# Attention denominators taken with the queries on the partitions, the output projected by head and scaled as it is added, and fewer dummy products

### What is the reference?

```python
def decoder(x, ctx):                                  # x: 1024 x 128, ctx: 6404 x 96
    x = layernorm(x + linear_attention(x))            # L0
    # L0 cross attention: 8 heads of 64, all 6404 context rows are keys
    q, k, v = heads(x @ Wq), heads(ctx @ Wk), heads(ctx @ Wv)
    x = layernorm(x + concat(softmax(q @ k.T / 8) @ v) @ Wo + bo)
    x = layernorm(x + routed_experts(x) + shared_expert(x))
    x = layernorm(x + softmax_attention(x))           # L1
    # L1 cross attention, twice: key and value are both [kv, kv], kv 64 wide
    f = bitnet_linear(x, W_txt)
    for Wa in (W_att0, W_att1):
        kv = bitnet_linear(image, Wa)                 # image: made of ctx
        k = concat(kv, kv)
        f = f + 0.1 * softmax(f @ k.T / sqrt(128)) @ k
    h = relu(bitnet_linear(concat(f, mean(image)), W_f1))   # int8 scale: max over the whole tensor
    x = layernorm(x + bitnet_linear(h, W_f2))
    return layernorm(x + x + low_rank_experts(x))
```

### Which lines change?

The product with ones is turned round: `ACC` is now the stationary matrix, 128 queries at a time, and one column of ones moves, so that a half of L0 has its denominators as 8 columns (two heads, four tiles of 128 queries), and the reciprocal is taken of 128 x 8 elements instead of 128 x 512. In L0 `ON` is not scaled any more; it is projected for each head by itself (64 rows of the array), and VectorE adds each 128 x 128 product to `R` times the head's reciprocal. In the last half the two heads' products alternate and go to banks 6 and 7. In the L1 cross attention the reciprocals (128 x 4) are spread over a diagonal and a product with ones brings them back to the free axis, where `ON` is scaled as before; that is one product more per quarter. The dummy products go from 18 to 16 after the last half of L0, from 10 to 5 before the experts' output, and from 44 to 13 after the last quarter.

```diff
@@ -118,13 +118,13 @@
     at = {s: [] for s in range(SLOTS + 1)}
     if p:
         at[3].append(("den", 2 * p - 1))
-        at[4].append(("den2", 2 * p - 1))
-        at[5].append(("wo", 2 * p - 1))
+        for h in range(2):
+            at[4 + h].append(("wo", (2 * p - 1, h)))
     if p == 0:
         at[12].append(("bits", 0))
     at[27].append(("den", 2 * p))
-    at[28].append(("den2", 2 * p))
-    at[29].append(("wo", 2 * p))
+    for h in range(2):
+        at[28 + h].append(("wo", (2 * p, h)))
     if p + 1 < PAIRS:
         n = p + 1
         at[0] += [("wk", n), ("q", (n, 0)), ("q", (n, 1))]
...
@@ -235,7 +237,7 @@
 
 def steps1(n, i):
 
-    first, last = (0 if n == 0 else 7), NU - 3
+    first, last = (0 if n == 0 else 6), NU - 3
     if n + 1 == QUARTERS or not first <= i <= last:
         return []
     k = last - first + 1
...
@@ -252,10 +254,10 @@
             at[len(SIDES) + k].append(x)
     else:
         at[1].append(("den", n - 1))
-        at[2].append(("den2", n - 1))
-        at[4].append(("fold", n - 1))
+        at[2].append(("spread", n - 1))
+        at[3].append(("fold", n - 1))
         if n < 3:
-            at[6].append(("query", n + 1))
+            at[5].append(("query", n + 1))
         if n == 1:
             for k, x in enumerate(NEXT_KV[NU - len(SIDES):]):
                 at[0 if k == 0 else 7 + k].append(x)
...
@@ -1381,28 +1386,23 @@
                     total = ACC[0:r, hf % 2, 0:w]
                     e.tensor_tensor(total, total, part, ALU.add).then_inc(S("acc"), 1)
 
-            def reciprocals(hf, k):
-
-                part = slice(k * HALF // 2, (k + 1) * HALF // 2)
-                e.wait_ge(S("den_ps"), hf + 1)
-                ins = e.reciprocal(DEN2[:, part], PS[:, 5, part])
-                if k:
-                    ins.then_inc(S("den_r"), 1)
-
-            def normalize(hf):
+            def reciprocals(n, w=NT):
+
+                e.wait_ge(S("den_ps"), n + 1)
+                e.reciprocal(RDN[:, n % 2, 0:w], PS[:, 5, 0:w]).then_inc(S("den_r"), 1)
+
+            def add_out(hf, h, b=5):
 
                 e.wait_ge(S("den_r"), hf + 1)
-                e.wait_ge(S("o_ev"), hf + 1)
-                part = ON[:, hf % 2 * HALF:(hf % 2 + 1) * HALF]
-                e.tensor_tensor(part, part, DEN2, ALU.mult).then_inc(S("on"), 1)
-
-            def add_out(hf):
-
-                e.wait_ge(S("wo_ps"), hf + 1)
+                e.wait_ge(S("wo_ps"), 2 * hf + h + 1)
+                e.wait_ge(S("r_add"), 2 * hf + h)
                 if hf == 0:
                     e.wait_ge(S("r_bias"), 1)
-                part = r2[:, hf % 2 * HALF:(hf % 2 + 1) * HALF]
-                e.tensor_tensor(part, part, bank(5), ALU.add).then_inc(S("r_add"), 1)
+                for t in range(4):
+                    part = R[:, hf % 2 * 4 + t, :]
+                    ins = e.scalar_tensor_tensor(part, PS[:, b, t * P:(t + 1) * P],
+                                                 RDN[:, hf % 2, 4 * h + t:4 * h + t + 1], part, ALU.mult, ALU.add)
+                ins.then_inc(S("r_add"), 1)
 
             def maximum(p, steps):
 
...
@@ -1550,11 +1547,10 @@
                     e.wait_ge(S("sc"), tile_no(2 * p + 1, 0, 0) + 1)
                     diagonals(1, 2, NT)
             add_up(2 * PAIRS - 1, NU - 1, 0)
-            reciprocals(2 * PAIRS - 1, 0)
-            reciprocals(2 * PAIRS - 1, 1)
-            normalize(2 * PAIRS - 1)
-            add_out(2 * PAIRS - 1)
-            e.wait_ge(S("r_add"), 2 * PAIRS)
+            reciprocals(2 * PAIRS - 1)
+            for h in range(2):
+                add_out(2 * PAIRS - 1, h, 6 + h)
+            e.wait_ge(S("r_add"), 4 * PAIRS)
             ln(2)
 
             def hidden(n, slot, routed):
...
@@ -1810,11 +1806,26 @@
 
                 r, u = divmod(n, 2)
                 part = slice(u * HALF, (u + 1) * HALF)
-                e.wait_ge(S("fold"), n + 1)
+                e.wait_ge(S("fold"), 2 * n + 2)
                 e.wait_ge(S("pre_b"), 1 if r == 0 else 2 + u)
                 e.scalar_tensor_tensor(XT[:, part], bank(5), 0.1, XT[:, part], ALU.mult,
                                        ALU.add).then_inc(S("fused_upd"), 1)
 
+            def spread(n):
+
+                e.wait_ge(S("den_r"), 2 * PAIRS + 2 * n + 1)
+                e.tensor_tensor(DEN_DIAG.rearrange("p (a b) -> p a b", b=P),
+                                ident[:, :].unsqueeze(1).to_broadcast([P, 4, P]),
+                                RDN[:, n % 2, 0:4].unsqueeze(2).to_broadcast([P, 4, P]),
+                                ALU.mult).then_inc(S("den_r"), 1)
+
+            def normalize(n):
+
+                e.wait_ge(S("fold"), 2 * n + 1)
+                e.wait_ge(S("o_ev"), 2 * PAIRS + n + 1)
+                part = ON[:, n % 2 * HALF:(n % 2 + 1) * HALF]
+                e.tensor_tensor(part, part, bank(5), ALU.mult).then_inc(S("on"), 1)
+
             def largest(u, out):
 
                 e.wait_ge(S("fused_upd"), 3 + u)
...
@@ -2117,19 +2128,20 @@
                 e.wait_ge(S("acc"), (hf + 1) * KT)
                 if dve_part(hf) < T:
                     e.wait_ge(S("acc_pool"), (hf + 1) * KT)
-                for h in range(2):
-                    ins = e.matmul(PS[h * HD:(h + 1) * HD, 5, :], ones[:, 0:HD],
-                                   ACC[:, hf % 2, h * HALF:(h + 1) * HALF], start=True, stop=True)
+                for k in range(NT):
+                    ins = e.matmul(PS[:, 5, k:k + 1], ACC[:, hf % 2, k * P:(k + 1) * P], ones[:, 0:1], start=True,
+                                   stop=True)
                 ins.then_inc(S("den_ps"), 1)
 
-            def project_out(hf):
+            def project_out(hf, h, b=5):
 
                 p, u = divmod(hf, 2)
-                e.wait_ge(S("on"), hf + 1)
+                rows = slice(h * HD, (h + 1) * HD)
+                e.wait_ge(S("o_ev"), hf + 1)
                 e.wait_ge(S("ld_pwo"), p * 16 + 16)
                 for t in range(4):
                     a = (u * 4 + t) * P
-                    ins = e.matmul(PS[:, 5, t * P:(t + 1) * P], ON[:, a:a + P], PWO[:, :], start=True, stop=True)
+                    ins = e.matmul(PS[:, b, t * P:(t + 1) * P], ON[rows, a:a + P], PWO[rows, :], start=True, stop=True)
                 ins.then_inc(S("wo_ps"), 1)
 
             def max_half(p, m, off, b, name):
...
@@ -2231,10 +2243,18 @@
                     if p + 1 == PAIRS:
                         beside((CHAIN, chain), s, SLOTS)
             values(2 * PAIRS - 1, NU - 1, 0)
-            e.wait_ge(S("r_add"), 2 * PAIRS - 1)
+            e.wait_ge(S("r_add"), 4 * PAIRS - 2)
             denominators(2 * PAIRS - 1)
-            project_out(2 * PAIRS - 1)
-            keep_busy(18, 3)
+            e.wait_ge(S("bev"), 2 * NKC)
+            e.wait_ge(S("o_ev"), 2 * PAIRS)
+            for t in range(4):
+                for h in range(2):
+                    rows = slice(h * HD, (h + 1) * HD)
+                    ins = e.matmul(PS[:, 6 + h, t * P:(t + 1) * P], ON[rows, (4 + t) * P:(5 + t) * P], PWO[rows, :],
+                                   start=True, stop=True)
+                    if t == 3:
+                        ins.then_inc(S("wo_ps"), 1)
+            keep_busy(16, 3)
             to_fm(2, 0, 2)
             for t in range(NT):
                 e.wait_ge(S("x_fm"), 2 + t // 4 + 1)
...
@@ -2336,7 +2356,7 @@
                 four(i)
             down(BLK, 2, 0)
             down(BLK + 1, 3, 1, stop=True)
-            keep_busy(10, 3)
+            keep_busy(5, 3)
             e.wait_ge(S("moe_fm"), 1)
             for t in range(NT):
                 ins = e.transpose(PS[:, t // 4, (t % 4) * P:(t % 4 + 1) * P], QS[:, t * P:(t + 1) * P], ident[:, :])
...
@@ -2456,16 +2476,20 @@
 
                 e.wait_ge(S("acc"), BEFORE_SC + (n + 1) * NU)
                 e.wait_ge(S("acc_pool"), pool_sums(n, NU - 1))
-                for k in range(2):
+                for t in range(4):
                     for g in range(2):
-                        ins = e.matmul(PS[g * HD:(g + 1) * HD, 5, :], ones[:, 0:HD],
-                                       ACC[:, n % 2, k * HALF:(k + 1) * HALF], start=(k == 0), stop=(k == 1),
-                                       skip_group_check=True)
+                        ins = e.matmul(PS[:, 5, t:t + 1], ACC[:, n % 2, g * HALF + t * P:g * HALF + (t + 1) * P],
+                                       ones[:, 0:1], start=(g == 0), stop=(g == 1))
                 ins.then_inc(S("den_ps"), 1)
 
+            def spread(n):
+
+                e.wait_ge(S("den_r"), 2 * PAIRS + 2 * n + 2)
+                e.matmul(bank(5), ones[:, :], DEN_DIAG, start=True, stop=True).then_inc(S("fold"), 1)
+
             def fold(n):
 
-                e.wait_ge(S("on"), 2 * PAIRS + n + 1)
+                e.wait_ge(S("on"), n + 1)
                 e.matmul(bank(5), DUP, ON[:, n % 2 * HALF:(n % 2 + 1) * HALF], start=True,
                          stop=True).then_inc(S("fold"), 1)
 
...
@@ -2534,12 +2558,13 @@
```

(37 more changed lines are left out.)

### What does the profiler show before the change?

How to read it: one execution, slowest core, us unless ns; L and a number is a source line. 1 busy time by engine, 2 the same in 40 slices (tenths; PEclk the granted TensorE clock), 3 DMA queues, 4 the chain that set the end, 5 groups by cost and what they waited for, 6 DMA issues and landing times.

```text
span 1667.9 us, 27024 instructions
## 1 busy us (share of the span) xinstructions
PE 1543.9 (93%) x9078; PEld 556.9 (33%) x9096; DVE 1286.4 (77%) x2306; ACT 1121.9 (67%) x1531; POOL 502.0 (30%) x490
## 2 busy tenths in 40 slices
PE   5878999999999999999999998899997979899986
PEld 3413223333333333333332323344444612222223
DVE  4798888778887778887789898877775666777765
ACT  6687777767877767877767786655553369676543
POOL 6302333434533434434400010345441012233100
PEclk8758999999999999999999999999999979999999
DMA  4000000000100000000010000111100000000000
GB/s 132 7 1 6 1 1 1 1 2 8 50 11 1 1 2 3 1 1 11 20 33 1 1 1 9 46 44 45 47 24 1 1 1 1 1 1 1 1 13 13
DMA packets 14833, 22.78 MB, mean 14 GB/s; under 512 B 1990, under 2 KB 11766, under 8 KB 14710
## 3 DMA queue, kind: packets, MB, share of 16 engines
q1 hardware_dynamic: 14710, 21.22, 4.5%
HBM read 20.69 MB, written 0.52 MB: 13 GB/s over the span
## 4 chain that ended last, share of the span: by engine, by line
PE 65%; issue 14%; DVE 10%; POOL 6%; ACT 4%; POOLq 0%; DMA 0%; DVEq 0%; ACTq 0%; SPq 0%
PE PS L2109 21%; PE PS L2095 14%; PE PS L2450 5%; POOL WRK L717 5%; PE PS L2141 5%; DVE KNB L1332 3%; PE PS L2437 3%; PE PS L1962 2%; PE PS L1954 2%; PE PS L2058 2%; DVE WRK L1382 2%; PE PS L2479 2%; PE PS L1936 1%; ACT KNB L918 1%; DVE QS L1388 1%
## 5 line engine op out<-in xcount | busy, mean ns | idle before, releaser
L1332 DVE CUSTOM_DVE_ANT_0 KNB<-PS,KNB 128x512 f16<-128x512 f32 (+2 forms) x500 | 338.6, 690 | 159.5 <-PE PS L2141 114.6
L1382 DVE TENSOR_TENSOR WRK<-WRK 128x768 f32<-128x768 f32 (+3 forms) x400 | 426.9, 1067 | 14.4 <-ACT WRK L898 7.2
L898 ACT ACTIVATE WRK<-PS 128x1024 f32<-128x1024 f32 (+1 forms) x408 | 400.9, 1022 | 52.0 <-PE PS L2095 44.9
L691 POOL TENSOR_TENSOR WRK<-WRK 128x256 f32<-128x256 f32 x300 | 282.1, 940 | 398.3 <-ACT WRK L898 396.3
L2109 PE MATMUL PS<-WRK,V 128*64 128x512 f32 (+1 forms) x1632 | 395.6, 605 | 0.0
L918 ACT ACTIVATE KNB<-PS 128x512 f16<-128x512 f32 (+2 forms) x306 | 180.7, 590 | 99.3 <-PE PS L2141 99.2
L2283 PE MATMUL PS<-WRK,KNB 128*128 128x512 f16 x828 | 188.6, 382 | 7.4 <-POOL WRK L717 2.7
L2109 PEld LDWEIGHTS PS<-WRK,V 128*64 128x64 f32 (+1 forms) x1632 | 99.2, 136 | 194.1 <-issue 159.4
L2095 PE MATMUL PS<-KNB,KB 64*128 64x512 f16 (+1 forms) x1224 | 156.4, 378 | 0.0
L2095 PE MATMUL PS<-Q,KB 64*128 64x512 f16 (+1 forms) x1224 | 152.6, 377 | 0.0
L1119 ACT ACTIVATE WRK<-PS 128x1024 f32<-128x1024 f32 x100 | 102.5, 1025 | 51.2 <-PE PS L2437 47.8
(11 more groups left out here) (375 smaller groups left out, 1844.9 us busy)
## 6 DMA issues: line engine op xcount, KB each, us to landing
V<-in_moe_w_dram SPq DMA_DIRECT2D x44, 192.0 KB, 2.4
KNB<-in_ctx_fm_dram SPq DMA_DIRECT2D x6, 384.0 KB, 7.9
X<-in_ctx_fm_dram SPq DMA_DIRECT2D x12, 192.0 KB, 2.4
CTX<-in_ctx_fm_dram SPq DMA_DIRECT2D x6, 384.0 KB, 3.9
BW<-in_bit_w_dram SPq DMA_DIRECT2D x1, 960.0 KB, 10.0
PWK<-in_pair_w_dram SPq DMA_DIRECT2D x4, 192.0 KB, 2.4
XT<-in_x_fm_dram SPq DMA_DIRECT2D x1, 512.0 KB, 4.3
X<-in_x_tm_dram SPq DMA_DIRECT2D x1, 512.0 KB, 11.4
```

What stands on the lines that cost most here:

```text
L691: e.tensor_tensor(total, total, part, ALU.add).then_inc(S("acc_pool"), 1)
L898: e.activation(PR[0:r, u % 2, b, :], bank(2 * b, 2 * b + 2, slice(0, r)), ACT.Exp).then_inc(S("exp"), 1)
L1332: return e.tensor_tensor_reduce(diffs, sums, diffs, 0.5, NEG, ALU.add, ALU.max, accum_out=out)
L1382: e.tensor_tensor(total, total, part, ALU.add).then_inc(S("acc"), 1)
```

### How fast was the old version?

| what | before |
|---|---|
| time, median of 3 | 1668.39 us (1667.56 to 1668.49) |
| the profiled execution | 1669.67 us, span 1667.9 us |
| TensorE busy | 1543.9 us (93%) |
| VectorE busy | 1286.4 us (77%) |
| ScalarE busy | 1121.9 us (67%) |
| GpSimd busy | 502.0 us (30%) |
| chain of waits that ended last | PE 65%, issue 14%, DVE 10%, POOL 6%, ACT 4% |
| mean granted TensorE clock | 0.96 of full speed |

### What happened to the run time?

| | before | after |
|---|---|---|
| median of 7 runs | 1668.49 us (1667.56 to 1672.37) | 1663.9 us (1662.91 to 1664.81) |
| the profiled execution's span | 1667.9 us | 1662.3 us |
| TensorE, VectorE busy | 1543.9, 1286.4 us | 1551.8, 1256.3 us |
| mean granted TensorE clock | 0.960 | 0.958 |

A forecast was written before the change was run, and what follows sets the result against it. TensorE was taken to bound the loop, with VectorE only delaying it at each half's end, and dummies to set the path at the end. 7.5 + 2.5 + 1 - 6 = 5 us faster gave 1663 us, range 1656 to 1669.

The forecast's parts named there:

- The dummies, not the data, set the path at the end: After the last quarter: 44 dummies hold back the first real product about 7.1 us; 13 end about when data come.
- The denominator path at the end gets 1.3 us shorter: Kernel's end: reciprocals of 3.37 us go, a spread (0.7) and one product (1.1) come, net about 1.3 us.
- Both parts at the end together: Kernel's end: fewer dummies and shorter denominator path, taken as 7.5 us since the last dummies may still outlast the data.
- The last half of L0 gives back 2.5 us: End of L0: reciprocals, scaling and projection give way to a projection without reciprocals and eight additions; about 2.5 us gained.
- Five fewer dummies before the experts' output give 1 us: Before the experts' output: five dummy products fewer were to gain 1 us.
- Seven halves of L0 lose 0.6 us each: L0 interior: 1.8 us of TensorE work added per half, about 1.2 of VectorE's delay recovered, 0.6 lost.
- Three quarters lose 0.7 us each: L1 quarters: an extra product costing 1.1 us was to lose about 0.7 us at each of three.
- The forecast's own way to the other side: Interior: no VectorE delay recovered, halves cost 1.8 us, quarters 1.1 (16 us) against 11 gained; 1673 us; slower overall: 0.09.
- Its remark that the clock could stay low after a shorter run of dummies: Behind the shortened dummy runs: a clock staying low would also work toward a slower kernel; no separate size or chance.

### Why was the prediction right in its time, and not in all its terms?

The forecast was 1663 us (1656 to 1669), measured were 1663.9 us. **The main cause of the gain is the run of dummy products after the last quarter, cut from 44 to 13.** In the kernel before the product behind them started 7.12 us after its operand was ready, in the changed kernel 0.05 us. With that number alone the kernel before took 1661.79 us (before beside it 1667.98); the changed kernel with 44 dummies put back took 1670.34 us. Everything else in the change adds up to nothing or a small loss of about 2 us (4.6 us measured for all of it, 6.2 for the one number).

- *The dummies, not the data, set the path at the end, worth about 7.1 us.* Right: 7.07 us by the two traces. Thirteen of them also held the clock: it stayed at 1.00 for the first 10 us behind them.
- *The denominator path at the end gets 1.3 us shorter.* This step failed. It was 0.59 us longer (12.07 us from the copy of `ON` to the operand, 11.48 before). The term took the product with the spread reciprocals and the fold at 1.1 us each; they ran at a granted clock of 0.50 and took 2.08 and 2.07 us. With 128 moving columns in the products ahead of them the same path took 10.28 us, 1.2 us less than before, which is nearly the forecast of the step. Both parts at the end together gave 6.5 us, not 7.5.
- *The last half of L0 gives back 2.5 us.* Right in size: 11.03 us became 8.46, in all four traces that hold the new L0 code. But 0.9 us of it is the clock: the old projection of 2.08 us ran at 0.50 and took 1.16 us at 1.00 in the first pair, which the forecast did not separate.
- *Five fewer dummies before the experts' output give 1 us.* This step failed by the clock ahead of it. The shorter run does give back 0.83 us (from the last expert product to the layernorm 8.84 us before, 8.01 after). But the stage from the layernorm behind the L0 cross attention to the one behind the experts took 229.92 us before and 230.09 after, because its start ran longer at half clock: the mean granted clock in its first 14 us was 0.88 before and 0.63 after, and the last expert product comes 222.08 us behind the layernorm's first row, 221.08 before. All four kernels with the new end of L0 show the 0.63. Whether its shorter chain or its two dummies less bring this about was not isolated.
- *Seven halves of L0 lose 0.6 us each.* Mis-sized: together they lost 0.81 us, not 4. The new products are 1.8 us longer by their rows (1.95 and twice 1.05 us, against 1.08 and 1.16), as forecast. But what could be had back was all of TensorE's idle time around a half's end, 1.51 us in the 11.21 us at the first one, and not 1.2 us; and TensorE's busy time grew by only 1.35 us there. In the first three pairs a half gains 0.16 us (11.21 to 11.05); only in the last pair, where 0.95 us could be had back, it loses 0.9 and 0.7.
- *Three quarters lose 0.7 us each.* Mis-sized the other way: 2.72, 1.83 and 0.90 us, 5.5 in all. A product more and the changed order were counted, the clock was not. With 128 columns moved instead of one, and nothing else different, two of the three quarters came 1.5 us shorter each and the kernel took 1659.91 us.

So two errors of some 3 us each, of opposite sign, cancelled: too much loss in L0, too little in L1. The two other misses, the denominator path and the experts' stage, took some 2 us off the gain, and they were made up where the forecast had no term. Between the two traces the stages that the change touches hold only 1.9 us of the 5.6 us between the two spans; 3.7 us stand in two stages in which both kernels issue the same instructions. That the time came out within 1 us of the forecast is in good part luck; what was right is the largest term. The forecast's own way to the other side, that no idle time is recovered, did not happen. Its remark that the clock could stay low after a shorter run of dummies named a mechanism that does cost time here, but gave it no term: it did not happen behind the 13 dummies at the end, it did happen behind the 16 after L0, and it cost most behind the new denominators of the quarters.

One part of the difference stays open. From the layernorm behind the experts to the first exponentials of L1 the traces of before and after differ by 2.5 us (100.34 and 97.84), with the same 427 products. The time goes with the clock: the mean granted clock of this stage was 0.89 to 0.92 in the three traces that took 97.8 us and 0.85 or 0.86 in the three that took 99.6 to 100.3. The three short ones are the kernels with the new L1 denominators and the three long ones those with the old, though that code comes only behind this stage. With one trace of each kernel this may be chance, and what puts the half clock there wasn't isolated. If it is no chance, the new L1 denominators give back here some of what they lose later.

### What carries over to other kernels?

Filler products in front of a wait are to be compared with the time at which that wait's operand is really ready: whatever they run past it is on the path, here 7.1 us by the trace and 6.2 us by the times for one number. A product with one moving column is cheap by the row that shows it, but what stands behind it may be paid at half clock. With 128 columns moved the sixteen passes cost 0.1 us more in each quarter here, and the median was 4.0 us lower (1659.91 us against 1663.9, from two sets of runs); the results need the PSUM room. And work added to the engine that sets the pace costs only what exceeds all of that engine's idle time around it, so the idle time is to be summed over the whole stretch, not read off one wait.

### What did the runs show of the hardware?

- Sixteen float32 passes with a full stationary matrix took 1.95 us with 1 moving column and 2.05 us with 128. So the columns hardly count in that time; the weight loads fill it (PEld busy 1.87 and 1.86 us).
- A stretch in which TensorE counts as busy throughout can be followed by half clock: in the changed kernel the granted clock fell to 0.50 for 3.4 us after one-column products following 0.76 us of idle time, and again after the next quarter, with no idle time ahead. With 128 columns moved in their place it stayed at 1.00. The one-column products in seven halves of L0 and behind quarter 3 left the clock at 1.00, so they don't bring it down each time. The Trainium skill, "TensorE: Matmul & The Clock Gate", section "What's actually happening", says that the clock is gated by how busy the array has lately been, to half or full rate only; the windows agree, with 0.50 and 1.00 wherever no change falls into them.
- Products of 64 rows for two heads in turn overlapped: sixteen passes in 1.16 us, while eight of one head alone took 1.05 us, both at a granted clock of 1.00.
- A reciprocal of 128 x 4 took 0.18 us, of 128 x 8 0.21 us, two of 128 x 256 3.37 us.
